# A GNN with attention on one Trainium2 core: each row block's factors spread over partitions by a DRAM round trip instead of TensorE transposes

**Profiler page.** One profiled execution on the slowest core, in us unless ns is written; L12 is line 12 of the kernel. 1 busy time (PEld: TensorE's weight loads), 2 busy tenths in 40 slices (PEclk: granted clock), 3 DMA queues, 4 the chain that ended last, 5 costly groups with the idle time before them and its releaser, 6 DMA issues.

```text
span 1050.2 us, 14785 instructions
## 1 busy us (share of the span) xinstructions
PE 1040.4 (99%) x5247; PEld 870.2 (83%) x5247; DVE 829.7 (79%) x1270; ACT 717.6 (68%) x1023; POOL 349.4 (33%) x167
## 2 busy tenths in 40 slices
PE   8999999999999999999999999999999999999998
PEld 7788888888888888888888888887888888888886
DVE  6978778887788787788788788779884666598886
ACT  5877665876667667667658667767884555577775
POOL 4566544646446446446445554100000000000000
PEclk9999999999999999999999999999999999999999
DMA  9988978798878978987987988888996766699991
GB/s 179 235 207 225 231 210 226 205 238 252 225 204 238 241 203 219 258 216 205 259 219 207 261 226 306 291 368 344 407 345 256 293 259 243 223 358 399 404 392 45
DMA packets 120857, 270.95 MB, mean 258 GB/s; under 512 B 8144, under 2 KB 94928, under 8 KB 113360
## 3 DMA queue, kind: packets, MB, share of 16 engines
q1 hardware_dynamic: 120208, 269.74, 83.6%
q10 hardware_dynamic: 576, 0.26, 0.1%
HBM read 195.00 MB, written 74.97 MB: 257 GB/s over the span
## 4 chain that ended last, share of the span: by engine, by line
PE 94%; DVE 2%; ACT 2%; issue 1%; DMA 0%; SPq 0%; DVEq 0%; ACTq 0%
PE bank L1083 16%; PE bank L1203 11%; PE bank L1198 11%; PE bank L1199 11%; PE bank L1097 10%; PE bank L1117 6%; PE bank L1134 6%; PE bank L1135 5%; PE bank L1113 5%; PE bank L1138 5%; PE bank L1114 5%; PE bank L1145 1%; PE bank L1219 1%; PE bank L1162 1%; DVE slots L592 0%
## 5 line engine op out<-in xcount | busy, mean ns | idle before, releaser
L416 POOL TENSOR_TENSOR asplit<-turned,asplit 128x1024 fp32r<-128x1024 f32 x128 | 306.7, 2396 | 295.1 <-ACT asplit L858 295.1
L867 ACT ACTIVATE probT<-bank 128x512 fp32r<-128x512 f32 x256 | 138.7, 594 | 174.0 <-PE bank L1097 173.9
L592 DVE TENSOR_SCALAR_CACHE_REDUCE slots<-bank 128x1024 f32<-128x1024 f32 x128 | 156.2, 1221 | 87.0 <-PE bank L1083 86.4
L1083 PE MATMUL bank<-keys,qsplit 128*128 128x512 f32 x768 | 197.9, 393 | 0.7 <-DVE slots L592 0.5
L623 DVE TENSOR_TENSOR probT<-bank,probT 128x512 fp32r<-128x512 f32 x256 | 163.2, 678 | 32.7 <-ACT probT L867 31.8
L1083 PEld LDWEIGHTS bank<-keys,qsplit 128*128 128x128 f32 x768 | 142.4, 188 | 31.6 <-DVE slots L592 0.8
L617 DVE STREAM_TRANSPOSE turned<-adj_raw 128x1024 f32<-128x1024 f32 x128 | 159.0, 1242 | 1.7 <-DMA adjT<-turned 1.4
L858 ACT ACTIVATE asplit<-turned 128x1024 fp32r<-128x1024 f32 x128 | 135.4, 1058 | 30.0 <-PE bank L1138 29.4
L876 ACT ACTIVATE slots<-slots,small 128x1024 f32<-128x1024 f32 x128 | 147.6, 1153 | 2.4 <-DVE small L599 1.4
L1097 PEld LDWEIGHTS bank<-ident,slots 128*128 128x128 f32 x1024 | 119.3, 140 | 16.8 <-ACT slots L876 0.4
L1097 PE MATMUL bank<-ident,slots 128*128 128x128 f32 x1024 | 132.7, 272 | 0.1
(11 more groups left out here) (188 smaller groups left out, 1728.3 us busy)
## 6 DMA issues: line engine op xcount, KB each, us to landing
adj_raw<-in_adj_dram SPq DMA_DIRECT2D x128, 512.0 KB, 8.6
adjT<-turned SPq DMA_DIRECT2D x128, 512.0 KB, 5.5
slots<-adjT SPq DMA_DIRECT2D x32, 2048.0 KB, 9.7
adj_raw<-adjT SPq DMA_DIRECT2D x24, 2048.0 KB, 9.8
h_dram<-h_new SPq DMA_DIRECT2D x14, 256.0 KB, 8.2
xb<-in_x_dram SPq DMA_DIRECT2D x32, 64.0 KB, 7.0
x_dram<-xb SPq DMA_DIRECT2D x8, 256.0 KB, 7.6
keys<-h_dram SPq DMA_DIRECT2D x2, 1024.0 KB, 11.6
```

Of the source, the lines that this page charges most:

```text
L416: nc.gpsimd.tensor_tensor(a_lo[n % 2], turned[n % NT], a_hi[n % 2].bitcast(f32), ALU.subtract)\
L592: nc.vector.tensor_scalar(slot[slot_of[b][j][i]], scores_of(n)[:, :], -1.0, None, ALU.mult, ALU.min, accum_out=pmin[:, c % 2, j, i:i + 1]) ...
L1083: last = mm(sco_ps[:, 512 * f:512 * (f + 1)], a, k[:, col:col + 512], start=s, stop=e)
```

**Starting point.**

| what | value |
|---|---|
| time, median of 3 (lowest to highest) | 1051.96 us (1051.82 to 1052.21) |
| the profiled execution | 1052.0 us, span 1050.2 us |
| PE busy | 1040.4 us (99%) |
| VectorE (DVE), ScalarE (ACT), GpSimd (POOL) busy | 829.7 (79%), 717.6 (68%), 349.4 us (33%) |
| POOL busy, 200 to 300 us | 52.18 us |
| granted TensorE clock | full in all 40 slices |
| share of the chain that ended last | PE 94%, DVE 2%, ACT 2% |
| transposes of `edge` (L1155) | 32, starting from 135.5 to 682.7 us |
| Exp of `edge` (L881) | 8, starting from 126.0 to 670.6 us, 0.20 us each |
| scaling on DVE (L647) | 8, 0.65 to 0.69 us each |
| DMA queue of SyncE | 120,208 packets, 269.74 MB, 83.6% of 16 engines |
| `xb<-in_x_dram`, 64 KB, issue to landing | 7.0 us |
| `adjT<-turned`, 512 KB, issue to landing | 5.5 us |

**Computes.**

```python
h = relu(layernorm(x))                      # x: 4096 x 128, float32
S = (h @ W_l) @ (h @ W_r).T                 # 4096 x 4096
O = softmax(S) @ h @ W_h @ W_g
x = x + (adj @ h + gamma * O)               # adj: 4096 x 4096
h = relu(layernorm(x))
scale = sum(d_list * filt * d_list, axis=0)
x = x + (adj @ (scale[:, None] * (adj @ (h @ weight))) + bias)
```

**Modification.** The transposes and the multiplication on VectorE are taken out. ScalarE issues a store of `edge` to a DRAM tensor (512 separate values of 4 bytes) right behind the Exp, and two cycles later, when that store has landed, a load that spreads these 512 values over all 128 partitions (2 KB each, 256 KB in all). The load goes to `hn` for block 0 and to `oT_second` for the others. GpSimd then multiplies in cycle `base[c] + 6`. ScalarE waits in its own queue for the store before it issues the load. The next block's queries no longer wait for `o_scaled`, as `misc[1]` isn't used for the factors any more.

```diff
--- before.py
+++ after.py
@@ -74,6 +74,7 @@
 
         adjT = nc.dram_tensor("adjT", [BLOCKS, 2, 2, P, LU * UE], f32).ap()
         h2_dram = nc.dram_tensor("h2_dram", [2, P, TILES, D], f32).ap()
+        edge_dram = nc.dram_tensor("edge_dram", [BLOCKS, CT, P], f32).ap()
         x1_dram = nc.dram_tensor("x1_dram", [BLOCKS, P, ROWS], f32).ap()
 
         stat_hi = sb("stat_hi", [P, TILES, D], f32r)
@@ -161,7 +162,7 @@
         sco_raw = sem("sco_raw"); sco_out = sem("sco_out"); max_ok = sem("max_ok"); exp_ok = sem("exp_ok")
         p_half = sem("p_half"); p_turned = sem("p_turned"); pT_hi_ok = sem("pT_hi_ok"); pT_lo_ok = sem("pT_lo_ok")
         pv_done = sem("pv_done"); o_out = sem("o_out"); att_raw = sem("att_raw"); att_ok = sem("att_ok")
-        rep_raw = sem("rep_raw"); o_scaled = sem("o_scaled"); o_sum = sem("o_sum")
+        edge_kept = sem("edge_kept"); rep_in = sem("rep_in"); o_scaled = sem("o_scaled"); o_sum = sem("o_sum")
         edge_in = sem("edge_in"); edge_ok = sem("edge_ok"); coef_ok = sem("coef_ok")
         adj_loaded = [sem(f"adj_loaded{i}") for i in range(2)]
         adj_turned = sem("adj_turned"); hi_ok = sem("hi_ok"); lo_pool = sem("lo_pool"); lo_dve = sem("lo_dve")
@@ -211,6 +212,8 @@
 
 
         first_done = {first_cycle[UNITS * c + UNITS - 1] + 1: c for c in range(BLOCKS)}
+
+        rep_of = [hn[:, :, :].rearrange("p j d -> p (j d)") if c == 0 else oT_second[:, :] for c in range(BLOCKS)]
         o_of = [oT_second if c == 0 else oT for c in range(BLOCKS)]
 
         turn_cycle = {max(n, UNITS * (c + 1) + 1): c for n, c in first_done.items()}
@@ -430,6 +433,12 @@
                 nc.gpsimd.tensor_tensor(h2_new[:, 1], hn[:, :, :], h2_new[:, 0].bitcast(f32), ALU.subtract)\
                   .then_inc(h2_lo_ok, 1)
 
+            def first_scaled(c):
+
+                pool.wait_ge(o_out, c + 1)
+                pool.wait_ge(rep_in, 16 * (c + 1))
+                nc.gpsimd.tensor_tensor(o_of[c][:, :], o_of[c][:, :], rep_of[c], ALU.mult).then_inc(o_scaled, 1)
+
             def step(ins, value):
 
                 ins.then_inc(srow_ok, 1)
@@ -491,6 +500,8 @@
                     step(nc.gpsimd.tensor_tensor(srow, fl[:, 0, :], fl[:, 1, :], ALU.add), 3)
                     nc.gpsimd.tensor_tensor(srow, srow, fl[:, 2, :], ALU.add).then_inc(srow_ok, 1)
                 for c in range(BLOCKS):
+                    if n == base[c] + 6:
+                        first_scaled(c)
                     if n == base[c] + 14:
                         keep_x1(c)
                     if n == base[c] + 15 and c < BLOCKS - 1:
@@ -626,7 +637,7 @@
             def coef_first(c):
 
                 dve.wait_ge(max_ok, 4 * (seq[c, 1] + 1))
-                wait(dve, rep_raw, c)
+                wait(dve, edge_kept, 16 * c)
                 nc.vector.tensor_tensor(edge, nmax[:, c % 2], pmin[:, c % 2, :, 2], ALU.subtract).then_inc(edge_in, 1)
                 dve.wait_ge(exp_ok, GB * (seq[c, 1] + 1))
                 nc.vector.tensor_reduce(rsum[:, :, :], rpart[:, c % 2].rearrange("p (g j i) -> p g j i", g=2, i=2),
@@ -639,12 +650,6 @@
                 link(nc.vector.tensor_tensor(ltot, ltot, rsum[:, 1], ALU.add))
                 link(nc.vector.reciprocal(ltot, ltot))
                 link(nc.vector.tensor_scalar(coef, ltot, gamma_sb[:, 0:1], None, ALU.mult))
-
-            def first_scaled(c):
-
-                dve.wait_ge(o_out, c + 1)
-                dve.wait_ge(rep_raw, c + 1)
-                nc.vector.tensor_tensor(o_of[c][:, :], o_of[c][:, :], misc[1], ALU.mult).then_inc(o_scaled, 1)
 
             def both_groups(c):
                 dve.wait_ge(pv_done, GB * (seq[c, 1] + 1))
@@ -754,8 +759,6 @@
                         coef_first(c)
                     if at == 9:
                         coef_second(c)
-                    if at == 4:
-                        first_scaled(c)
                     if at == 8:
                         both_groups(c)
                     if at == 10:
@@ -879,6 +882,24 @@
             def edge_exp(c):
                 act.wait_ge(edge_in, c + 1)
                 nc.scalar.activation(edge, edge, ACT.Exp).then_inc(edge_ok, 1)
+
+            def keep_edge(c):
+
+                act.wait_ge(edge_ok, c + 1)
+                act.dma_start(edge_dram[c].rearrange("j p -> p j"), edge, allow_slow_non_contiguous=True)\
+                  .then_inc(edge_kept, 16)
+
+            def spread_edge(c):
+                act.wait_ge(edge_kept, 16 * (c + 1))
+                if c == 0:
+
+                    act.wait_ge(products_ok, 4)
+                else:
+
+                    act.wait_ge(att_raw, 1)
+                    act.wait_ge(o_scaled, c)
+                src = edge_dram[c].rearrange("j p -> (j p)")
+                act.dma_start(rep_of[c], src[None, :].to_broadcast([P, ROWS])).then_inc(rep_in, 16)
 
             def o_take(c):
 
@@ -986,6 +1007,9 @@
                 for c in range(BLOCKS):
                     if n == base[c] + 1:
                         edge_exp(c)
+                        keep_edge(c)
+                    if n == base[c] + 3:
+                        spread_edge(c)
 
                 if n == 9:
                     act.wait_ge(xvar_ok, 2)
@@ -1144,16 +1168,6 @@
                 for j in range(CT):
                     last = tr(misc[k % 2][:, P * j:P * (j + 1)], uT[:, P * j:P * (j + 1)], ident[:, :])
                 last.then_inc(rows_raw, 1)
-
-            def replicate(c):
-
-                pe.wait_ge(edge_ok, c + 1)
-
-                pe.wait_ge(q_split, min(c + 3, QB))
-                wait(pe, att_ok, c)
-                for j in range(CT):
-                    last = tr(misc[1][:, P * j:P * (j + 1)], edge[:, j:j + 1].to_broadcast([P, P]), ident[:, :])
-                last.then_inc(rep_raw, 1)
 
             def att_rows(c):
                 pe.wait_ge(o_sum, c + 1)
@@ -1274,10 +1288,9 @@
                 for c in range(BLOCKS):
                     at = n - base[c]
                     if at == 6 and c + 2 < BLOCKS:
-                        pe.wait_ge(o_scaled, c + 1)
+
+                        wait(pe, att_ok, c)
                         queries(c + 2)
-                    if at == 3:
-                        replicate(c)
                     if at == 9:
                         att_rows(c)
```

**Estimate beforehand.** The prediction took TensorE to bound the kernel: 1052.0 us, less 3.5 us for the removed transposes, plus 0.8 us for delay from ScalarE's issues, gives 1049.3 us, with a range of 1047.6 to 1058 us.

**After the run.** Slower: a run takes 1.4% more time than it did.

The changed kernel takes 1065.9 us (median of 4 runs, 1065.34 to 1070.06) beside 1051.89 us before: ratio 1.0141, 95% interval 1.0128 to 1.0153. It is 14 us slower. The profiled execution took 1065.76 us, with a span of 1064.0 us.

The account below looks back on a forecast made before the run.

Parts of the forecast that it names:

- TensorE bounds the kernel: Where the change acts, TensorE is busy 99% of the span; time taken off its queue comes off the end.
- four transposes a block removed: On TensorE's path in each of 8 blocks: 0.44 us less a block, 3.5 us in all.
- GpSimd takes the multiplication: In each block, the multiplication takes GpSimd an estimated 1.2 us and fits the 2.60 us it sat idle there.
- 0.8 us are given back: ScalarE's two added issues, about 0.7 and 0.3 us, delay GpSimd's low part for TensorE: 0.1 us a block.
- The store needs 6 to 8 us: In each block, the store, its packets between SyncE's, ends just short of two cycles, about 9.5 us, so ScalarE doesn't wait.
- the last block's packets alternate with packets of 16 KB: Last-block risk: 32 small packets alternating with SyncE's 16 KB packets take 19 us against 12 us between Exp and use.
- The strongest way to the other side: Late store stops ScalarE, TensorE runs dry: last block 5 to 6 us, others about 0.5 each; slower by over 0.2%: chance 0.3.

**Why the prediction was wrong.**

**The main cause of the outcome.** The store of each block's factors writes 512 separate values of 4 bytes side by side into DRAM. It takes 14.6 us to land (median of 8 blocks), and in the first block, during its last 6 us, all 16 DMA engines together move 20 to 98 GB/s, although they are 50% to 90% busy. The mean there is 44 GB/s, against 113 GB/s in the same 6 us of the kernel before. ScalarE, which works in program order, stands before the load until the store has landed, and TensorE runs dry behind it (idle 21.7 us of the span, 9.8 us before). The other queue's transfers come late as well. ScalarE's wait is worth 12.2 us, the late transfers 5.1 us. With the same 512 values put 64 bytes apart, and ScalarE still waiting, the kernel took 1048.68 us instead of 1065.9; with the same bytes in 128 pieces of 16 bytes also 1048.68 us.

**TensorE bounds the kernel, and four transposes a block removed are worth 3.5 us.** Right. With the store left out the kernel took 1048.57 us beside 1051.9 us, 3.3 us less.

**GpSimd takes the multiplication at about 1.2 us, without cost.** Right: 1.30 us each in the changed kernel, and the 3.3 us above were gained with it.

**0.8 us are given back for ScalarE's issues.** Too high. Its two issues took 0.38 and 0.33 us (0.7 and 0.3 us were forecast), and with both in place and the store in pieces of 16 bytes the kernel took 1048.68 us, 3.2 us under the 1051.9 us before; so of the 3.5 us they cost an estimated 0.3 us.

**The store needs 6 to 8 us, just short of the 9.5 us of two cycles.** This is the step that failed. It priced 32 small packets on each engine, between those of SyncE's queue at 0.117 us each, and took the passing of the last packet for the landing. Measured were 9.4 to 17.0 us. In the first block the packets came out about as priced: all 528 had gone by 8 us after the issue, but the store landed after 14.6 us. In the last block, with SyncE's queue nearly empty, they had gone by within 2 us, and the store landed after 9.4 us; with the values 64 bytes apart it landed after 1.9 us there. What the sum had no term for is the time between the last packet and the landing, which small pieces side by side make long. Nor did the last block's packets alternate with packets of 16 KB for 19 us, as the prediction feared.

In the Trainium skill, the page "DMA: Bandwidth & Descriptors" says, in its section "Rules for kernel authors", that a non-contiguous last dimension is lowered to one descriptor for each element and should be made contiguous; the packets of q10 agree (5,952 with the store, 1,728 without it, 528 for each store), and with 16-byte pieces the kernel took 1048.68 us. Its section "Specifications" says that below 512 bytes the DMA does a read-modify-write. That alone does not explain this case, as 4-byte pieces 64 bytes apart are below 512 bytes too and landed without the choke, and so did 16-byte pieces side by side; what matters is many 4-byte pieces next to each other. That read-modify-writes of one stretch of DRAM wait for each other is a possible reading, but no run shows it.

**The strongest way to the other side: ScalarE stands still and TensorE runs dry, 1057 us.** This mechanism is part of what came, but mis-sized and misplaced. The prediction put 5 to 6 us on the last block and 0.5 us on each of the other seven; on 1049.3 us that adds up to 1057.8 to 1058.8 us, not 1057. In fact the last block's store landed fastest, in 9.4 us, and cost nothing: the lag at its Exp, 16.9 us, is the whole difference between the spans of the two kernels compared here (1064.0 and 1047.1 us). By the start of each block's Exp on ScalarE's timeline, the changed kernel falls behind the one with the stored values 64 bytes apart as follows:

| block | store issued to load issued, us | lag at this block's Exp, us | lag gained until the next |
|---|---|---|---|
| 1 | 14.6 | -0.8 | 1.3 |
| 2 | 15.0 | 0.5 | 6.1 |
| 3 | 17.0 | 6.6 | 2.3 |
| 4 | 15.3 | 8.9 | 5.5 |
| 5 | 14.2 | 14.4 | 0.5 |
| 6 | 14.7 | 15.0 | 0.9 |
| 7 | 13.6 | 15.9 | 1.0 |
| 8 | 9.5 | 16.9 | |

Nearly the same landing time goes with a lag of 6.1 us in one block and of 0.5 us in another. The lag holds both the wait and the choke; why the second and the fourth block lose most was not tested. Two steps, taken in this order, make up 1065.9 - 1048.6 = 17.3 us:

- ScalarE's wait: 12.2 us. With the load freed of the store and the store kept, the kernel took 1053.69 us. With the true load issued two cycles later it took 1055.76 us, 10.1 us less than the changed kernel, so most of this is had back by order alone.
- The choke on the other transfers: 5.1 us, the difference between 1053.69 us with the store and 1048.57 us without. Added alone to the kernel before, the store cost about 7.7 us. VectorE waits for the stores of its turned tiles: 16.6 us in all with the store added alone, 11.4 us in the changed kernel, 1.4 us before. ScalarE waits for VectorE in turn (10.0 us in the changed kernel). The prediction had no such term: ScalarE's queue would only wait for SyncE's, never hold it up.

The same page of the Trainium skill says, in its section "Issuing engines are not separate DMA queues", that transfers issued by different engines all run on the same 16 DMA engines and interleave; this case's trace agrees, as with the transfers on ScalarE's queue SyncE's `adjT` stores landed after 6.4 us in the median, against 5.5 us before (5.9 us with the values 64 bytes apart).

A small part of the loss is a slower clock. In the fourth block TensorE was idle for 3.7 us behind ScalarE, and then worked at half its clock. The changed kernel, stretches of 3 us (PE busy, instructions, granted clock, DMA share, GB/s), and its chain there:

```profile
360.00:363.00 3.00, 0.71 (x4) 0.88 1.03 230
363.00:366.00 3.00, 3.00 (x10) 0.55 1.11 240
```

```profile
345.92 15.27 DMA edge_dram<-small
361.19 0.02 issue
361.21 0.33 ACTq L902
...
361.64 0.61 ACT uT L923
362.25 0.04 issue
362.29 1.11 PE bank L1169 x4
363.41 0.43 PE bank L1158
363.83 0.43 PE bank L1159
364.26 0.43 PE bank L1158
364.69 0.43 PE bank L1159
365.11 0.78 PE bank L1162 x2
...
369.52 0.23 PE bank L1158
```

Four matmuls at L1169 took 1.11 us where those of an earlier block took 0.44, and a unit of six 2.50 us instead of 1.37 us: 0.67 + 1.13 = 1.8 us that show as busy time, not as idle. Over the whole span, against the kernel with the values 64 bytes apart, TensorE's idle time grew by 11.4 us and its busy time by 5.5 us for the same 5,215 matmuls; where the other 3.7 us of busy time come from was not followed up. A granted clock of 0.55 is about the lower of TensorE's two levels, 1.2 GHz beside 2.4 GHz.

**What to carry to other kernels.**

Before a few values are sent through DRAM, look at how they are cut and where the pieces go: 512 adjacent 4-byte writes made a 2 KB store take 14.6 us and held up the transfers of another queue, while the same bytes in runs of 16 bytes were harmless. A queue's share of DMA time (1.2% here) does not show what it does to the others; the moved GB/s beside a high busy share does. And where an engine has to wait for a transfer in its own queue, count in cycles from the slowest landing, not from the time in which the packets pass; a wait two cycles later took 10.1 us off here. A store in 16-byte runs whose order GpSimd undoes while multiplying would be the version to build; it wasn't tried.

**What the runs showed of the hardware.**

- 512 writes of 4 bytes side by side landed in 14.6 us and pressed all DMA traffic to 20 to 98 GB/s for 6 us in the first block; the same 512 writes 64 bytes apart landed in 8.6 us without doing so, and 128 writes of 16 bytes in 7.3 us (medians). How far apart writes have to be, between 4 and 64 bytes, was not measured, nor whether the size or the number of the 16-byte pieces is what made them harmless.
- The packets of a store and its landing are two things. In the last block, with little else on the DMA engines, the 528 packets of the 4-byte store went by within 2 us, and it landed after 9.4 us side by side and after 1.9 us spaced.
- While the first store had passed but not landed (134.2 to 141 us), a packet of the other queue took 0.90 us on average, against 0.14 us in the kernel before.
- The store that nobody waits for cost 5.1 us with the transposes gone and 7.7 us with them in place. The intervals (2.9 to 7.2 us and 5.8 to 9.6 us) overlap, so it is open whether these differ.
- A stretch of TensorE at half its clock followed 3.7 us of idle time (granted clock 0.55 in 3 us), worth 1.8 us that the page counts as busy time.
- The broadcast of 2 KB to 128 partitions (256 KB) was free for this kernel though SyncE's queue alone took 83.6% of the DMA engines' time: with it and GpSimd's multiplication in place of the transposes, 3.3 of the 3.5 us of TensorE's time were gained (that run had no store).
